# Second attention of an audio tower: 32-row products of two heads side by side, maxima of the next group beside the scores of this one, four result tiles

**Profile.** How to read it: one execution, slowest core, us unless ns; L and a number is a source line. 1 busy time by engine, 2 the same in 40 slices (tenths; PEclk the granted TensorE clock), 3 DMA queues, 4 the chain that set the end, 5 groups by cost and what they waited for, 6 DMA issues and landing times.

```text
span 2406.8 us, 42756 instructions
## 1 busy us (share of the span) xinstructions
PE 2234.9 (93%) x13937; PEld 1782.4 (74%) x13937; DVE 1605.6 (67%) x3849; ACT 1200.4 (50%) x1751; POOL 402.3 (17%) x602
## 2 busy tenths in 40 slices
PE   8689999999999999999999979999999999994897
PEld 3368988898888888898889856666656565652786
DVE  1466766777666766676677758777877787783333
ACT  2454544445444545454444536655666565652442
POOL 1000000000000000000000011323323332333344
PEclk9679999999999999999999989999999999996998
DMA  4000000000000000000000000000000000001774
GB/s 116 0 1 1 1 0 0 0 0 0 0 0 0 0 0 0 0 0 0 0 0 0 0 0 1 10 9 17 9 9 13 13 9 9 15 11 52 257 249 119
DMA packets 25718, 55.32 MB, mean 23 GB/s; under 512 B 10198, under 2 KB 10204, under 8 KB 25552
## 3 DMA queue, kind: packets, MB, share of 16 engines
q1 hardware_dynamic: 13392, 41.42, 5.6%
q0 software_dynamic: 11712, 12.37, 2.0%
q10 hardware_dynamic: 576, 1.06, 0.1%
HBM read 40.10 MB, written 15.68 MB: 23 GB/s over the span
## 4 chain that ended last, share of the span: by engine, by line
PE 67%; DVE 17%; issue 6%; DMA 4%; POOL 3%; ACT 1%; DVEq 1%; POOLq 0%; SPq 0%; ACTq 0%
PE ps L508 22%; DVE mx L1216 6%; PE ps L481 5%; PE ps L519 5%; PE ps L495 4%; PE ps L496 4%; PE ps L454 3%; PE ps L456 3%; PE ps L455 3%; PE ps L416 3%; DMA out<-y,xr 2%; PE ps L636 2%; PE ps L620 2%; PE ps L621 2%; PE ps L488 1%
## 5 line engine op out<-in xcount | busy, mean ns | idle before, releaser
L508 PE MATMUL ps<-val,prob 124*128 124x129 f32 x4864 | 606.0, 275 | 0.2 <-ACT prob L862 0.2
L508 PEld LDWEIGHTS ps<-val,prob 124*128 124x128 f32 x4864 | 591.9, 192 | 18.5 <-ACT prob L862 0.4
L862 ACT ACTIVATE prob<-ps 124x992 f32<-124x992 f32 x256 | 243.5, 998 | 250.5 <-PE ps L496 250.5
L1148 DVE TENSOR_REDUCE mx<-ps 124x2 f32<-124x992 f32 x256 | 292.8, 1186 | 99.4 <-PE ps L481 99.3
L1216 DVE TENSOR_REDUCE mx<-ps 124x2 f32<-124x992 f32 x258 | 294.1, 1180 | 3.7 <-PE ps L605 1.7
L1423 POOL MEMSET prob<- 124x64 f32 (+6 forms) x224 | 70.0, 313 | 1305.1 <-PE ps L488 1288.6
L921 ACT ACTIVATE prob<-ps 124x992 f32<-124x992 f32 x256 | 246.6, 993 | 77.8 <-PE ps L621 75.9
L620 PE MATMUL ps<-qb,kb 128*124 128x496 f32 x512 | 212.2, 414 | 25.2 <-DVE mx L1216 15.7
L1123 DVE TENSOR_SCALAR mixed<-ps,rden 128x16 f32<-128x16 f32 (+7 forms) x944 | 209.3, 331 | 6.6
L495 PE MATMUL ps<-xb,yb 68*124 68x496 f32 x512 | 209.7, 410 | 0.8 <-DVE xb L1129 0.8
L496 PE MATMUL ps<-xa,ya 128*124 128x496 f32 x512 | 199.2, 389 | 0.0
(11 more groups left out here) (184 smaller groups left out, 3617.3 us busy)
## 6 DMA issues: line engine op xcount, KB each, us to landing
we<-in_moe_w SPq DMA_DIRECT2D x39, 578.0 KB, 4.8
xr<-routed SPq DMA_DIRECT2D x39, 258.0 KB, 4.0
toks<-in_xt SPq DMA_DIRECT2D x4, 750.0 KB, 9.7
routed<-pad SPq DMA_DIRECT2D x5, 258.0 KB, 4.2
out<-y,xr POOLq DMA_INDIRECT x78, 3.7
routed<-pad ACTq DMA_DIRECT2D x4, 258.0 KB, 4.3
mixed<-in_att_w SPq DMA_DIRECT2D x1, 1024.0 KB, 19.7
routed<-pay,place_i POOLq DMA_INDIRECT x64, 4.2
```

The lines of the kernel that those rows point to most:

```text
L508: mm = pe.matmul(bank[:, at:at + D + 1], prob[h % 2][:, t, col:col + 128], val[:, t, h, :], start=opens and t == 0, stop=closes and t == N ...
L862: act.activation(prob[h % 2][:, 2 * half:2 * half + 2, offset(h):offset(h) + S], sc[0:R, 2 * half:2 * half + 2, 0:S], ACT.Exp, scale=1.0 / ...
L1148: dve.tensor_reduce(mx1[:, 64 + 2 * half:66 + 2 * half], sc[0:R, 2 * half:2 * half + 2, 0:S], AX.X, ALU.max).then_inc(max_done, 1)
```

**Old kernel.**

| | before |
|---|---|
| time, median of 3 (lowest to highest) | 2406.59 us (2404.37 to 2409.28) |
| time of the profiled execution | 2408.66 us |
| its span | 2406.8 us |
| busy, share of the span: PE, DVE, ACT, POOL | 93%, 67%, 50%, 17% |
| mean granted TensorE clock | 0.966 of full speed |
| second attention, about | 1411 to 2228 us of the span |
| experts, about | 2228 to 2397 us of the span |

**Computes.**

```python
def attn(x, Wq, bq, ...):                      # second attention, inside _L0_ffn_ref
    q = (x @ Wq + bq).reshape(b, s, H, HD)     # H = 8 heads of HD = 16
    k = (x @ Wk + bk).reshape(b, s, H, HD)
    v = (x @ Wv + bv).reshape(b, s, H, HD)
    scores = einsum('bqhd,bkhd->bhqk', q, k) / sqrt(HD)
    o = einsum('bhqk,bkhd->bqhd', softmax(scores, -1), v).reshape(b, s, d) @ Wo + bo
    h = layernorm(x + o, ln1_g, ln1_b)
    probs = softmax(h @ gate_W + gate_b); idx, gw = argmax(probs), max(probs)
    hid = gelu(h @ W1[e] + b1[e]);  out = (hid @ W2[e] + b2[e]) of the picked expert e = idx, times gw

h = relu(conv over 5 frames of x + b), normalised per feature      # _L0_tok_ref
h = h + attention with 8 heads of 64 (layernorm(h))                # _L0_attn_ref
h = h + _L0_ffn_ref(layernorm(h))                                  # batch 16, 496 tokens, 128 features
```

**Patch.** Four heads' q and k stay in one tile of 128 partitions (`qa`, `qb`, `ka`, `kb`, two of each by group), and a product for one head reads its 32 partitions alone. A unit is one tile of tokens and two heads: their two products go to two row positions of the array and to the two banks of a pair. The maxima of the next group are made beside the scores of this one, unit by unit; the maxima of a group are kept in a 128-column tile, turned by four transposes, and put behind q in one VectorE operation for all four heads. The low parts of q and k are made by one more TensorE product that takes the high part off the sum in PSUM, in place of the two VectorE operations, two ScalarE operations and the copies of 32 rows by ScalarE and GpSimd. Values are made for all 8 heads at once, copies of the row's features go from VectorE to GpSimd, the work behind the attention (output product, norm, gate, routing) is one batch row behind, and the experts have four result tiles `y` in place of two.

```diff
-        qa = [sb(f"qa{i}", [128, S], F32R) for i in range(4)]
-        qb = [sb(f"qb{i}", [128, S], F32R) for i in range(4)]
+        q_hi = [sb(f"q_hi{i}", [128, S], F32R, ctx=a2) for i in range(2)]
+        minus_low = sb("minus_low", [128, 128], F32R, ctx=a2)
+        side = sb("side", [128, G2], ctx=a2)
+        qa, qb, ka, kb = ([sb(f"{n}{i}", [128, S], F32R, ctx=a2) for i in range(2)] for n in ("qa", "qb", "ka", "kb"))
+        prob2 = sb("prob2", [R, 4, NT, S], ctx=a2)
-        y = [sb(f"y{i}", [128, TC, D], ctx=a3) for i in range(2)]
+        y = [sb(f"y{i}", [128, TC, D], ctx=a3) for i in range(YB)]
+        MAX_PAIR = [2 * i % 3 for i in range(8)]
+        SCORE_PAIR = [(2 * i + 1) % 3 for i in range(8)]
+        PROJ_PAIR, TURN_PAIR = 16 % 3, 17 % 3
...
@@ TensorE @@
+            def project2(m, g, b):
+
+                pe.wait_ge(z2_split, b + 1)
+                if not isinstance(m, int) or m > 1:
+                    pe.wait_ge(exp2_done, 8 * (m - 2) + 7)
+                elif m:
+                    pe.wait_ge(max2_done, 8)
+                for bank, base, made in ((0, P_WQ, q_made), (1, P_WK, k_made)):
+                    w = slice(base + 128 * g, base + 128 * (g + 1))
+                    split_product(pair[PROJ_PAIR][:, bank, 0:S], v_hi[:, w], v_lo[:, w], zc_hi[:, :], zc_lo[:, :],
+                                  ).then_inc(made, 1)
+
+            def take_high(m, g):
+
+                for bank, high, done, less in ((0, q_hi[g], qh_done, q_less), (1, ka[g], ka_done, k_less)):
+                    pe.wait_ge(done, m + 1)
+                    pe.matmul(pair[PROJ_PAIR][:, bank, 0:S], minus_low[:, :], high[:, :], start=False,
+                              stop=True, skip_group_check=True).then_inc(less, 1)
+
+            def max_unit(m, g, i, alone=False):
+
+                t, half = unit(i)
+                if i == 0:
+                    pe.wait_ge(qa_done, m + 1)
+                if alone:
+                    if i >= 3:
+                        pe.wait_ge(max2_done, i - 2)
+                    elif i == 2:
+                        pe.wait_ge(kb_done, m + 1)
+                elif i == 1:
+                    pe.wait_ge(qb_done, m)
+                elif i or not isinstance(m, int) or m > 1:
+                    pe.wait_ge(exp2_done, 8 * (m - 1) + max(i - 1, 0))
+                for a in range(2):
+                    r = slice(64 * half + 32 * a, 64 * half + 32 * a + 32)
+                    mm = pe.matmul(pair[MAX_PAIR[i]][0:R, a, 0:S], qa[g][r, t * R:(t + 1) * R], ka[g][r, :], start=True,
+                                   stop=True, tile_position=(r.start, 0))
+                mm.then_inc(s2_made, 1)
+
+            def turn_max2(m, g):
+                pe.wait_ge(max2_done, 8 * m + 8)
+                for t in range(NT):
+                    mm = pe.transpose(pair[TURN_PAIR][:, 0, t * R:(t + 1) * R], mx2[g][:, t, :], ident[0:R, 0:R])
+                mm.then_inc(max2_turned, 1)
+
+            def score_unit(m, g, i, alone):
+
+                t, half = unit(i)
+                tok = slice(t * R, (t + 1) * R)
+                if i == 0:
+                    pe.wait_ge(qb_done, m + 1)
+                    pe.wait_ge(kb_done, m + 1 if alone else m + 2)
+                elif alone:
+                    pe.wait_ge(exp2_done, 8 * m + max(i - 2, 0))
+                else:
+                    pe.wait_ge(max2_done, 8 * (m + 1) + i)
+                for lhs, rhs, first in ((kb[g], qb[g], True), (ka[g], qa[g], False)):
+                    for a in range(2):
+                        r = slice(64 * half + 32 * a, 64 * half + 32 * a + 32)
+                        mm = pe.matmul(pair[SCORE_PAIR[i]][0:R, a, 0:S], lhs[r, tok], rhs[r, :], start=first, stop=not first,
+                                       tile_position=(r.start, 0))
+                mm.then_inc(st2_made, 1)
-            def maxima2(n, g, j, use, first=False):
-                pe.wait_ge(qa_done, 1 + n + 1)
-                for half in range(2):
-                    if not first:
-                        pair_free(pe, n, use + half)
-                    for t in range(2):
-                        tok = slice((2 * half + t) * R, (2 * half + t + 1) * R)
-                        mm = pe.matmul(pair[PAIR[use + half]][0:R, t, 0:S], qa[j][:, tok], ka[g][:, :], start=True, stop=True)
-                    mm.then_inc(s2_made, 1)
-
-            def turn_max2(n, j):
-                pe.wait_ge(max2_done, 2 * n + 2)
-                pe.matmul(pm[32 * j:32 * j + NT, 0:R], mx[:, :], ident[0:R, 0:R], start=True, stop=True,
-                          tile_position=(0, 32 * j)).then_inc(max2_turned, 1)
-
-            def scores2(n, g, j, use):
-                pe.wait_ge(max2_kept, n + 1)
-                for half in range(2):
-                    pair_free(pe, n, use + half)
-                    for t in range(2):
-                        tok = slice((2 * half + t) * R, (2 * half + t + 1) * R)
-                        dst = pair[PAIR[use + half]][0:R, t, 0:S]
-                        pe.matmul(dst, kb[g][:, tok], qb[j][:, :], start=True, stop=False)
-                        mm = pe.matmul(dst, ka[g][:, tok], qa[j][:, :], start=False, stop=True)
-                    mm.then_inc(st2_made, 1)
-
-            def mix2(m, g):
-
-                if isinstance(m, int) and m == 0:
-
-                    pe.matmul(pv[:, 0:S], cst[:, C_ONES:C_ONES + 128], cst[:, C_BLK:C_BLK + S], start=True,
-                              stop=True).then_inc(o4_made, 1)
-                    return
-
-                pe.wait_ge(exp2_done, 2 + m * 8)
-                pe.wait_ge(v2_kept, 1 + m)
+            def mix2(b, g, post):
...
+                    more = not (last and g)
+                    for i in range(8):
+                        if more:
+                            max_unit(m + 1, 1 - g, i)
+                        score_unit(m, g, i, alone=not more)
+                        if i == 0 and (g or post):
+                            turn_o4(m - 1)
+                        if g == 0:
+                            if i == 1 and routes:
+                                rank(b - 2)
+                            if i == 2:
+                                values2(b, routes)
+                            if i == 3 and post:
+                                turn_o(b - 1)
+                            if i == 6 and post:
+                                out_product(b - 1)
+                        elif post:
+                            if i == 2:
+                                turn_t(b - 1)
+                            if i == 4:
+                                logits(b - 1)
+                    if not last:
+                        project2(m + 2, g, b + 1)
+                    if more:
+                        turn_max2(m + 1, 1 - g)
+                    if not last:
+                        take_high(m + 2, g)
+                    mix2(b, g, post)
...
@@ ScalarE @@
-            def q_high(m, g):
-
+            def project_parts(m, g):
+
+                q, k = (pair[PROJ_PAIR][:, i, 0:S] for i in range(2))
                 act.wait_ge(q_made, m + 1)
-
-                act.wait_ge(qb_done, 4 + m * 4)
-                act.activation(q_hi[:, :], pm[:, 0:S], ACT.Identity, bias=w2a[:, P_BQ + g:P_BQ + g + 1]).then_inc(q_hi_done, 1)
-                act.wait_ge(q_hi_done, m + 1)
-                act.activation(q_part[:, :], q_hi[:, :].bitcast(F32), ACT.Identity, bias=side[:, 1 + g:2 + g],
-                               scale=side[:, 0:1]).then_inc(q_part_done, 1)
-
-            def k_high(m, g):
+                act.activation(q_hi[g][:, :], q, ACT.Identity, bias=w2a[:, P_BQ + g:P_BQ + g + 1]).then_inc(qh_done, 1)
                 act.wait_ge(k_made, m + 1)
-                act.activation(ka[g][:, :], pm[:, 0:S], ACT.Identity, bias=w2a[:, P_BK + g:P_BK + g + 1]).then_inc(ka_done, 1)
-                act.wait_ge(ka_done, m + 1)
-                act.activation(k_part[:, :], ka[g][:, :].bitcast(F32), ACT.Identity, bias=side[:, 3 + g:4 + g],
-                               scale=cst[:, C_NLO:C_NLO + 1]).then_inc(k_part_done, 1)
-
-            def keep_qa(m, j):
-
-                rows_j = slice(32 * j, 32 * j + 32)
-                act.wait_ge(q_mixed, m + 1)
-                act.wait_ge(st2_made, m * 8 + 2 * j + 2)
-                act.copy(qa[j][rows_j, :], q_mix[rows_j, :].bitcast(F32)).then_inc(qa_done, 1)
-
-            def exps(n, j, use):
-                for half in range(2):
-                    act.wait_ge(st2_made, 8 + 2 * n + half + 1)
-                    act.activation(prob2[j][:, 2 * half:2 * half + 2, :], pair[PAIR[use + half]][0:R, :, 0:S], ACT.Exp,
-                                   scale=float(E2) ** -0.5).then_inc(exp2_done, 1)
+                act.activation(ka[g][:, :], k, ACT.Identity, bias=w2a[:, P_BK + g:P_BK + g + 1]).then_inc(ka_done, 1)
+                act.wait_ge(q_less, m + 1)
```

(247 more changed lines are left out.)

287 lines of the change are left out of this document (80 added, 207 removed).

**Estimate beforehand.** The prediction had TensorE bounding the second attention before the change and VectorE, not running full, after it. Its terms summed as 2406.6 - 136 (batch rows) + 8 (ends) - 12 (experts) = 2267 us, range 2215 to 2335.

**Outcome.** The edit cost 1.4% of the run time.

The changed kernel takes 2442.69 us (median, 2439.21 to 2445.92), the kernel before 2407.94 us in the same comparison: a ratio of 1.0141, with an interval of 1.0114 to 1.0168. It is 1.4% slower, where 5.8% faster was forecast.

The account below looks back on a forecast made before the run.

Parts of the forecast that it names:

- That TensorE bounds the second attention of the kernel before: Second attention, kernel before: TensorE sets the pace, busy 44.5 of 47.0 us in one batch row at full clock.
- That products on separate row groups overlap: Second attention, maxima and scores: products paired on separate row groups overlap, taking 10.8 us a batch row off TensorE.
- that TensorE keeps its full clock: Second attention: TensorE's times were taken at the full granted clock; a fall to the lower level appeared only in a rival.
- its rival: Second attention: pairs do not overlap, group-end gaps lower the clock; batch row 49 us, kernel about 2435; slower given 0.05.
- The other rival: Second attention: pairs do not overlap but the clock holds; batch row some 43 us, kernel about 2340; no separate chance given.
- TensorE's work of a batch row: Second attention: 10.8 us off by overlap, about 4 more from fewer narrow turns and split value products, so some 30 us.
- VectorE then bounds: Second attention: with TensorE down to some 30 us a batch row, VectorE at 28.8 us bounds, though not running full.
- VectorE's work of a batch row: Second attention: six copies of maxima, four mixing passes and two plain copies go, from 36.5 to 28.8 us.
- The batch row: Second attention: 38.5 us a batch row, 8.5 less than before; sixteen rows save 136 us.
- gaps and hand-offs: Second attention, each batch row: two group-end gaps of 3 to 4 us each, and PSUM hand-offs of 2 us.
- The ends of the stage: Second attention's ends: the first group's maxima and the last group's scores stand alone, costing 8 us back.
- The experts: Experts, where TensorE idles 16.3 of 169 us: four result tiles lift most waits on stores, saving 12 us.

**Why the prediction was wrong.**

The kernel was forecast at 2267 us, from 2407 before, and took 2442.7. The main cause of the slower kernel is TensorE's clock in the second attention. The change makes maxima and scores in units of two heads, whose two 32-row products lie side by side, so that 64 of the array's 128 rows are at work in them. In a batch row the granted clock is then 0.67 on average where it was 1.00: two thirds of the time at 1.2 GHz. TensorE's products of a batch row take 46.8 us of busy time, and 34.8 us when the same number of instructions runs at the full clock over 64 rows each. The kernel with 64-row products, otherwise unchanged, took 2313.8 us; the one with 32-row products 2442.7 us. The 129 us between them are what the few rows cost in this kernel.

**That TensorE bounds the second attention of the kernel before** was right: 44.5 of 47.0 us busy at the full clock.

**That products on separate row groups overlap** was right. Two 32-row products take 0.39 us together, and the next two start 0.23 us after them, the pace of one 128-row product.

**The failed step: that TensorE keeps its full clock.** The prediction took every term of TensorE from rows at granted clock 1.00 and subtracted half the products, as if the pace of the rest were given. It put a fall of the clock only into its rival, tied to pairs that do not overlap and to gaps at the group ends. What happened is that the pairs overlap and the clock falls all the same, among the units and not at the ends: in one row it read 1.00 from 1701.8 to 1707.8 us and 0.50 from 1707.8 to 1721.2 us, while TensorE was busy for 12.3 of those 13.4 us. In the same row it fell again at 1728.4 us, with TensorE busy for all of the 6 us from 1722 to 1728. At the group ends, where products over all or nearly all rows run without a gap, it came back. So the rival's 2435 us came near the measured 2442.7 by luck: it had the fall of the clock, but neither of its conditions held.

The other rival, no overlap at the full clock with a row of 43 us and 2340 us, describes the kernel with 128-row products one after the other: a row of 44.0 us, and 2334.2 us in a single execution.

That waits alone do not make it shows in the fall at 1728.4 us, ahead of which there was none for 6 us. That the rows do shows in the kernel with products over 64 rows: with longer waits of TensorE (514 of 600 us busy, against 548) its clock over that stretch was 0.93, against 0.66. Two more results agree. Taking away three quarters of the waits for VectorE (42.1 to 10.9 us in 600) with 32-row products, by maxima over half the columns, raised it only to 0.76. And 512 added products over 128 rows raised it to 0.89 and made the kernel 28 us faster, while as many added ones over 32 rows, side by side, raised it to 0.72 and changed the time by 1 us; but the 128-row ones also left TensorE almost no waits ahead of the scores (0.5 us in 600, against 29.8), so this last pair does not part rows from waits. Waits have a share: among the kernels with 32-row pairs the clock rose with TensorE's busy time (548, 555, 571 and 584 of 600 us; 0.66, 0.72, 0.76 and 0.89). And the share is not small in time: the shorter maxima, which also relieve VectorE, made the kernel 100 us faster in a single execution. The Trainium skill, "TensorE: Matmul & The Clock Gate", section "What's actually happening", says that the clock gate is set by how busy TensorE has been recently. The trace agrees in that waits moved the clock, but the busy share that the profile prints does not tell it: it was 91% with the clock at 0.66 and 86% with the clock at 0.93.

**TensorE's work of a batch row**, forecast at some 30 us at the full clock once the pairs overlap, was 34.8 in the full-clock row of the kernel with 64-row pairs: 9.7 us less than before in place of 14.8. The forecast did not count the four new products a row that take the high part off, 0.48 to 0.49 us each by themselves; the rest was not taken apart. So the step "VectorE then bounds" did not hold at the full clock either: in that row of 41.3 us TensorE was busy 34.8 and VectorE 29.1, and neither runs full.

**VectorE's work of a batch row**, forecast at 28.8 us, measured 28.75. The six copies of maxima and the four mixing passes went as counted, but the time was not set by VectorE's busy time: in the changed kernel it waited 183.8 of 600 us for TensorE's maxima.

**The batch row**, forecast at 38.5 us, took 51.2. Of the 12.7 us between them 9.9 are the clock (41.3 us in a row wholly at the full clock, with 64-row products) and 2.8 were mis-sized: the forecast allowed 9.7 us of gaps and hand-offs beside VectorE's 28.8, and in that row it was 12.1 beside 29.1. With the clock mostly full the forecast stands in direction, but the 64-row kernel is at 2313.8 us and not at 2267.

**The ends of the stage**, forecast at 8 us more, came out about 21 us shorter: the stage takes 822.5 us before and 868.5 after, and 16 rows of 47.0 and 51.2 us leave 70 and 49 us. That is a remainder, and no run took it apart.

**The experts**, forecast at 12 us less, gave 10.7 us in the traces, and with two result tiles put back the kernel took 12.0 us more. This term was right.

Together: 16 times 12.7 is 203 us lost against the forecast, the ends give back 29, and the experts take 1: 175 us, of the 176 from 2267 to 2443. Since the ends are a remainder, that the sum closes is no further proof.

What stays open: no run had 32-row pairs at the full clock throughout, so that such a row would take the 41.3 us of the 64-row one rests on the two having the same number of instructions and waits in the same places. How the rows in use and the waits together make the clock was not worked out. In the kernels with 64- and 128-row products the values multiplied differ too; the added 128-row products over the kernel's own values raised the clock as well. Four 32-row products side by side, which would use all rows, were not tried.

**What to carry to other kernels.**

Before halving TensorE's time by packing small products, ask what the packing leaves at work: if fewer rows of the array are in use than before, price the stretch at both levels of the clock, since two products that share the time of one at half the clock have gained next to nothing: here a pair took 0.41 us at the lower clock, and two 128-row products one after the other 0.45 at the full one. Read the granted clock beside the busy share; 91% busy said nothing of the loss here. And look for the stretch in which the clock comes back: what runs there and not elsewhere is a lead to the cause. If the clock has fallen, products that run over more of the array, with rows that add nothing, can be cheaper than the ones made small: here as many products over 128 rows, one after the other, made the kernel 108.5 us faster than the 32-row pairs, in a single execution.

**What the runs showed of the hardware that was not expected.**

- The granted clock in 600 us of the second attention went with the rows in use: 1.00 with 128-row products, 0.93 with pairs of 64, 0.66 with pairs of 32, with TensorE busy 97%, 86% and 91% of the time.
- The clock fell to its lower level behind 6 us in which TensorE was busy all the time: first with the mix, then with 32-row pairs between products of 128 and fewer columns.
- Useless work made the kernel faster: 512 more products over 128 rows took the time from 2442.7 to 2414.9 us. As many over 32 rows cost nothing that can be told (2443.9 us), with the clock at 0.72 in place of 0.66.
- Pairs of 64 rows overlap as pairs of 32 do: in the kernel with 64-row products such pairs take 0.39 us and the next begin 0.23 us later.

The last point in TensorE's timeline of the kernel with 64-row products:

```profile
1726.83 0.39 PE L634 MATMUL ps<-qa,ka 64*124 64x496 f32 x2
1727.06 0.39 PE L610 MATMUL ps<-ka,qa 64*124 64x496 f32 x2
```
